# First norm's residual added by the vector engine from a token-major copy of x, with new instruction orders

## The chip, the cores and the metric

The kernel runs on the 8 cores of one Trainium2 chip. Each core has its own 4 of the 32 samples and no core waits for another. The metric is the device time of the slowest core in microseconds, as the median of several runs. Engines are called PE (matrix), DVE (vector), ACT (scalar), POOL (GpSimd) and SP (the queue that issues the DMAs here).

## What is computed

Two layers are applied to `x` (32 samples, 256 tokens, 128 features) with an adjacency code `adj` (256x256 per sample). The reference, cut to what matters here:

```
# layer 0: attention in 8 heads, values chosen by the code, then two residual norms
attn = softmax(q @ k.T / 4)
out  = sum over r of (attn * (adj == r)) @ v_r
x1 = norm(x + out @ Wo + bo) * g1 + beta1          # the first norm: the change is here
x2 = norm(x1 + gelu(x1 @ W1 + b1) @ W2 + b2) * g2 + beta2
# layer 1: two graph-attention hops, then two residual norms
h  = hop(hop(x2))      # hop: e = Wh1 + Wh2.T, leaky, masked softmax over axis 1, att @ Wh
x3 = norm(x2 + h) * g_ln1 + b_ln1
y  = norm(x3 + relu(x3 @ w_ff1 + b) @ w_ff2 + b) * g_ln2 + b_ln2
```

## The kernel before

**Work and stages.** A core holds its 4 samples (b = 0 to 3) at once. Tensors lie either feature-major (features on the partitions, 256 tokens along the row, as `x_t` comes in) or token-major (tokens on the partitions in 2 chunks c of 128, as the norms want them). Each sample goes through: projections; `scores` (PE) and `reduce_max` (DVE, L693) for the row maxima; `turn_max` and `max_copy`; `scores_t` (PE, L478, L482) and `exp_unit` (ACT, L308); `mask` (DVE, L711) and `values` (PE, L496); `spread_denominators`, `inverse_denominators`, `normalize` (DVE L770, ACT L313 and L315, DVE L776). Then come four sums in PSUM, each followed by a norm (n = 0 to 3): `attention_sum` (PE, n = 0), `ff_sum` (PE L588, n = 1 and 3) and the second `back` (n = 2). In between lie `hidden` (PE, L575) with `hidden_act` (ACT, L348), and for the two hops h `front_wh`, `front`, `edges_in` (ACT, L355), `edges` (DVE, L835 and L840), `exps` (ACT, L361), `weigh` (DVE, L848 and L851) and `back` (PE, L620 and L626).

**The residual in a sum.** `go_around(b, n)` (L532) opens each sum's bank: two PE transposes against the identity (L536) put the feature-major residual there as tokens, one bf16 matmul (L540) adds the bias, and the product is accumulated on top. For n = 0 the residual is `x_t[b]`. `statistics(b, n)` (L786, L790) reads the bank with `bn_stats` and `bn_aggr`; `inverse_std` (ACT, L319 and L322) takes the inverse root; `norm` (L797) reads the bank again and writes `unit`, which `turn` (PE, L564) turns back and `keep_turned` (ACT, L327) scales.

**What sets the order.** Each engine has one list of steps, written out by hand in its `program` (or at the end of its block), and runs it strictly in that order; a step waits on semaphores for what it needs. Eight PSUM banks are shared: three pairs take turns for `scores` and `scores_t`, so that a set of scores can't start until two earlier units of 1024 columns have been read out by `reduce_max` or `exp_unit` (`banks_free`). `gelu_table` (L338) and `exp_table` (L341) load ACT's function table between the exponentials and the gelus. After a first part common to all inputs, PE and DVE read a flag and branch; only the branch for adjacency codes 0 and 1 is run with these inputs.

**Queues.** SP issues all loads in one list (L192 to L203) and then the four stores. POOL prepares constants, the value weights, the three bias rows (`split_biases`, L231 to L239), the split maxima (`split_max`, L217 and L219) and `spread_a` (L244).

Of the kernel before, what the change touches and what calls it, by code (L numbers as in the profile page):

```python
# [6 lines left out]
F32 = mybir.dt.float32  # L7
BF16 = mybir.dt.bfloat16
I32 = mybir.dt.int32
ALU = mybir.AluOpType  # L10
# [53 lines left out]
          ("w_g", (D, 2, D), F32), ("rows", (NROWS, D), F32), ("biases", (3, 3 * D), F32)]  # L64


def build(nc, a, out):
    ctx = ExitStack()
    with ctx:
# [6 lines left out]
        def sems(name, n):  # L76
# [23 lines left out]
        w_late = sb("w_late", [128, W_END])  # L100
# [48 lines left out]
        first_in, adj_in_sem, v_in, v_rest_in, biases_in, rows_in, gw_in = (sem(n) for n in (  # L149
            "first_in", "adj_in", "v_in", "v_rest_in", "biases_in", "rows_in", "gw_in"))  # L150
# [38 lines left out]
        with nc.Block() as block:  # L189
            @block.sync  # L190
            def _(sp):
# [8 lines left out]
                sp.dma_start(gw[:, :, 0:D], a["w_g"]).then_inc(gw_in, 16)  # L200
                sp.dma_start(w_late[:, W_2:W_END], a["w_late"][:, W_2:W_END]).then_inc(late_in[1], 16)
# [8 lines left out]
            def _(pool):  # L210
# [52 lines left out]
                value_weights(); split_biases(); split_max(0); split_max(1); spread_a(); split_max(2); split_max(3)  # L263

            @block.scalar
            def _(act):
# [106 lines left out]
                exp_unit(0, 2); take_signs(); exp_unit(0, 3); max_copy(1); exp_unit(1, 0); inverse_denominators(0)  # L373
                keep_prepared(); exp_unit(1, 1); exp_unit(1, 2); inverse_std(0, 0); exp_unit(1, 3); keep_turned(0, 0)
# [18 lines left out]
            def _(pe):
# [550 lines left out]
```

## Time and profile before

| | us |
|---|---|
| median of 3 runs (120.49 to 121.13) | 120.94 |
| the profiled execution | 120.65 |
| span of its slowest core (cores 117.3 to 118.9) | 118.9 |
| outside that span | 1.75 |
| PE busy (weight loads alone) | 107.7 (81.7) |
| DVE busy | 89.7 |
| ACT busy | 81.0 |
| POOL busy | 11.7 |
| granted PE clock, mean per core | 0.983 to 0.995 |

A busy time is the time in which an instruction of that engine was running. The profile's chain of waits goes back from the last instruction to whatever released it, and so shows which engine set the time in each stretch. Matmul ends are modelled: matmuls overlap, and what a group of them really takes of PE is better read from start to start.

### The profile page before, as it was taken

To read this page: it belongs to the slowest core of one execution; us is meant where nothing else is said; L and a number is where in the kernel's file an instruction comes from. 1 tells how busy PE (TensorE), PEld (TensorE's weight loads), DVE (VectorE), ACT (ScalarE), POOL (GpSimd) and SP (SyncE) were. 2 spreads that over 40 slices of the span, in tenths; PEclk is the share of its full clock that TensorE was granted. 3 is DMA by queue.
4 is the path that set the end of the run, shared out by engine and by line. 5 is a ranking of instruction groups with operands and counts; after the bars stand their busy time and mean duration, and the time that the engine had idled before them with its cause. 6 is when DMAs were issued, how large, how long until landed. Compare 5 with 4: busy or idle time off the path is not lost.

```text
span 118.9 us, 2659 instructions; the slowest of 8 cores (117.3 to 118.9 us)
## 1 busy us (share of the span) xinstructions
PE 107.7 (91%) x1028; PEld 81.7 (69%) x1028; DVE 89.7 (75%) x246; ACT 81.0 (68%) x179; POOL 11.7 (10%) x32
## 2 busy tenths in 40 slices
PE   6999889989999999999999999999998999999900
PEld 6865465645675558657694877898867979989800
DVE  4129996999789977997994694577897868676760
ACT  4164834771395659967799959996899879278410
POOL 7179702000100001000000000000000000000000
PEclk9999999999999999999999999999999999999995
DMA  3899950000000000000000000000000000001111
GB/s 94 175 294 282 307 134 6 0 0 6 0 0 6 3 0 0 6 0 8 0 0 6 0 0 0 0 0 6 0 3 0 0 0 3 6 0 44 50 68 32
DMA packets 2422, 4.56 MB, mean 38 GB/s; under 512 B 227, under 2 KB 1766, under 8 KB 2278
## 3 DMA queue, kind: packets, MB, share of 16 engines
q1 hardware_dynamic: 2406, 4.34, 13.1%
q8 instruction: 10, 0.16, 0.6%
q14 instruction: 6, 0.05, 0.1%
HBM read 3.82 MB, written 0.52 MB: 37 GB/s over the span
## 4 chain that ended last, share of the span: by engine, by line
PE 60%; ACT 19%; DVE 13%; issue 3%; DVEq 0%
PE bank L496 9%; PE pair L478 6%; PE pair L454 6%; DVE row_max L693 5%; PE pair L588 5%; ACT hid L348 4%; PE pair L575 4%; PE bank L588 3%; PE bank L397 3%; PE bank L575 3%; ACT v_base L361 3%; ACT probs L308 3%; ACT hid L355 3%; PE pair L620 3%; DVE probs_one L711 3%
## 5 line engine op out<-in xcount | busy, mean ns | idle before, releaser
L711 DVE SCALAR_TENSOR_TENSOR probs_one<-adj_in,probs 128x1024 f32<-128x1024 int32 x16 | 19.3, 1218 | 2.8 <-ACT probs L308 2.8
L693 DVE TENSOR_REDUCE row_max<-pair 128x4 f32<-128x1024 f32 x16 | 19.1, 1218 | 2.4 <-PE pair L454 2.3
L308 ACT ACTIVATE probs<-pair 128x1024 f32<-128x1024 f32 x16 | 15.9, 1021 | 4.9 <-PE pair L482 4.9
L575 PE MATMUL pair<-heads_qk,w_late 128*128 128x256 f32 x48 | 12.1, 382 | 0.2 <-ACT heads_qk L327 0.2
L588 PE MATMUL pair<-w_late,hid 128*128 128x128 f32 x96 | 12.0, 275 | 0.0
L588 PEld LDWEIGHTS pair<-w_late,hid 128*128 128x128 f32 x96 | 11.4, 192 | 0.1
L348 ACT ACTIVATE hid<-pair,first 128x256 f32<-128x256 f32 x24 | 10.1, 488 | 1.8 <-PE pair L575 1.8
L454 PE MATMUL pair<-heads_qk 32*128 32x256 f32 x128 | 9.2, 399 | 1.6 <-DVE row_max L693 1.4
L478 PE MATMUL pair<-heads_qk 32*128 32x256 f32 x128 | 10.1, 400 | 0.4 <-ACT probs L308 0.2
L496 PE MATMUL bank<-probs,v_base 128*32 128x256 f32 x128 | 10.1, 387 | 0.0
L496 PE MATMUL bank<-probs_one,v_one 128*16 128x256 f32 x128 | 9.9, 379 | 0.0
L575 PEld LDWEIGHTS pair<-heads_qk,w_late 128*128 128x128 f32 x48 | 8.6, 190 | 1.2 <-ACT heads_qk L327 0.4
L454 PEld LDWEIGHTS pair<-heads_qk 32*128 32x128 f32 x128 | 6.0, 184 | 4.7 <-issue 2.4
L786 DVE BATCH_NORM_STATS2 stat<-pair 128x6 f32<-128x128 f32 x24 | 5.9, 287 | 3.7 <-PE pair L588 1.5
L361 ACT ACTIVATE v_base<-hid,neg_top 128x256 f32<-128x256 f32 x16 | 8.0, 504 | 0.5 <-DVE neg_top L840 0.5
L319 ACT ACTIVATE inv_std<-mean_var,eps 128x2 f32<-128x2 f32 x16 | 4.7, 292 | 5.1 <-DVE mean_var L790 4.8
L835 DVE SCALAR_TENSOR_TENSOR hid<-hid 128x256 f32<-128x256 f32 x16 | 6.1, 421 | 2.1 <-ACT hid L355 2.1
L478 PEld LDWEIGHTS pair<-heads_qk 32*128 32x128 f32 x128 | 5.3, 184 | 3.4 <-issue 2.0
L797 DVE TENSOR_SCALAR heads_qk<-pair,mean_var,inv_std 128x128 f32<-128x128 f32 x18 | 6.5, 402 | 0.7 <-ACT inv_std L322 0.7
L840 DVE CUSTOM_DVE_ANT_0 hid<-hid,hidden_bias 128x256 f32<-128x256 f32 x16 | 6.1, 420 | 0.0
L301 ACT COPY max_t<-pair 128x256 bf16<-128x256 bf16 x4 | 1.5, 372 | 6.5 <-PE pair L465 6.5
L496 PEld LDWEIGHTS bank<-probs_one,v_one 128*16 128x16 f32 x128 | 3.9, 97 | 2.8
(140 smaller groups left out, 212.6 us busy)
## 6 DMA issues: line engine op xcount, KB each, us to landing
adj_in<-in_adj_t SPq DMA_DIRECT2D x1, 1024.0 KB, 7.7
w_late<-in_w_late SPq DMA_DIRECT2D x1, 768.0 KB, 11.7
w_late<-in_w_late SPq DMA_DIRECT2D x1, 512.0 KB, 9.2
out_t<-result SPq DMA_DIRECT2D x4, 128.0 KB, 2.0
first<-in_first SPq DMA_DIRECT2D x1, 269.0 KB, 2.9
v_weights<-in_v_first SPq DMA_DIRECT2D x1, 256.0 KB, 4.7
x_rest<-in_x_t SPq DMA_DIRECT2D x1, 256.0 KB, 4.4
v_weights<-in_v_rest SPq DMA_DIRECT2D x1, 256.0 KB, 11.2
```

The source lines that it names most:

```text
L308: nc.scalar.activation(probs[:, b % 2, q, :], pair[at % 3][:].rearrange("p g i -> p (g i)"), ACT.Exp).then_inc(exp_done, 1)
L348: nc.scalar.activation(hid[b][:, c, :], (X_BANK, Y_BANK)[half][b][:, at:at + N], (ACT.Gelu, ACT.Relu)[f], bias=cols[:, col:col + 1]).then_ ...
L361: last = nc.scalar.activation(att[b][:, c, :], edge[b][:, c, :], ACT.Exp, scale=-1.0, bias=neg_top[b][:, c:c + 1], accum_out=total[b][:, c ...
L454: last = nc.tensor.matmul(banks[g][:, N * j:N * j + N], heads_qk[b][two, j, 128 * c:128 * c + 128], heads_qk[b][two, 2, :], start=True, st ...
L478: nc.tensor.matmul(banks[g][:, N * j:N * j + N], heads_qk[b][two, 2, 128 * c:128 * c + 128], heads_qk[b][two, j, :], start=True, stop=False)
L496: last = nc.tensor.matmul(PV_BANK[32 * g:32 * g + m, N * grp:N * grp + N], w, rhs, start=group_start, stop=True, skip_group_check=True)
L575: last = nc.tensor.matmul((X_BANK, Y_BANK)[half][b][:, at:at + N], (w1, wf1)[f][:, 128 * c:128 * c + 128], ff_in[b], start=True, stop=True)
L588: last = nc.tensor.matmul(X_BANK[b][:, 128 * t:128 * t + 128], hid[b][:, c, 128 * t:128 * t + 128], (w2, wf2)[f][:, c, :], start=False, st ...
L693: nc.vector.tensor_reduce(row_max[:, b % 2, c, 2 * half:2 * half + 2, :].rearrange("p g j -> p (g j)"), pair[at % 3][:].rearrange("p g (j ...
L711: nc.vector.scalar_tensor_tensor(out=heads(probs_one[:, q, :]), in0=code, scalar=1.0, in1=src, op0=ALU.is_equal, op1=ALU.mult).then_inc(ma ...
L797: last = nc.vector.tensor_scalar(unit[b][:, c, :], token_sum(b, n, c), mean_var[b][:, c, 0:1], inv_std[b][:, c:c + 1], ALU.subtract, ALU.mult)
L835: nc.vector.scalar_tensor_tensor(out=leaky[b][:, c, :], in0=edge[b][:, c, :], scalar=SLOPE, in1=edge[b][:, c, :], op0=ALU.mult, op1=ALU.ma ...
```

## The change

The input `x_tok`, the same x in token-major order (512 KB for each core), is loaded by one more DMA. For n = 0 `go_around` no longer turns `x_t[b]`; the bias matmul opens the bank. `statistics(b, 0)` first adds the bank to `x_tok[:, b]` in SBUF with one DVE instruction of 128x256, waits for it, and both `bn_stats` and `norm` then read SBUF instead of PSUM. In addition the lists of PE, DVE, ACT and POOL are in other orders.

```diff
                 sp.dma_start(gw[:, :, 0:D], a["w_g"]).then_inc(gw_in, 16)
+                sp.dma_start(x_tok[:], a["x_tok"]).then_inc(tok_in, 16)
                 sp.dma_start(w_late[:, W_2:W_END], a["w_late"][:, W_2:W_END]).then_inc(late_in[1], 16)
...
-                value_weights(); split_biases(); split_max(0); split_max(1); spread_a(); split_max(2); split_max(3)
+                value_weights(); split_max(0); spread_a(); split_biases(); split_max(1); split_max(2); split_max(3)
...
-                    at = (x_t[b], ff_in[b], hop_first[b], ff_in[b])[n]
-                    for c in range(NC):
+                    at = (None, ff_in[b], hop_first[b], ff_in[b])[n]
+                    for c in range(NC if n > 0 else 0):
...
-                            "p c d -> p (c d)"), start=False, stop=False, skip_group_check=True)
+                            "p c d -> p (c d)"), start=(n == 0), stop=False, skip_group_check=True)
...
-                    return SUM_BANK[n][b][:, 128 * c:128 * c + 128]
+                    return x_tok[:, b, c, :] if n == 0 else SUM_BANK[n][b][:, 128 * c:128 * c + 128]
...
                     dve.wait_ge(sum_mm[n], b + 1)
+                    if n == 0:
+                        if b == 0:
+                            dve.wait_ge(tok_in, 16)
+                        nc.vector.tensor_tensor(x_tok[:, b], SUM_BANK[n][b][:, 0:N].rearrange(
+                            "p (c d) -> p c d", c=NC), x_tok[:, b], ALU.add).then_inc(added, 1)
+                        dve.wait_ge(added, b + 1)
```

The orders, where the prediction speaks of them (ACT, then PE, then DVE):

```diff
-                exp_unit(0, 2); take_signs(); exp_unit(0, 3); max_copy(1); exp_unit(1, 0); inverse_denominators(0)
-                keep_prepared(); exp_unit(1, 1); exp_unit(1, 2); inverse_std(0, 0); exp_unit(1, 3); keep_turned(0, 0)
+                take_signs(); exp_unit(0, 2); exp_unit(0, 3); max_copy(1); inverse_denominators(0); keep_prepared()
+                exp_unit(1, 0); exp_unit(1, 1); exp_unit(1, 2); inverse_std(0, 0); exp_unit(1, 3); keep_turned(0, 0)
...
-                inverse_std(1, 0); exp_unit(3, 2); keep_turned(1, 0); exp_unit(3, 3); gelu_table()
-                hidden_act(1, 0, 0); edges_in(0, 0); hidden_act(1, 0, 1); exp_table(); exps(0, 0)
-                inverse_denominators(3); inverse_std(2, 0); inverse_std(1, 1); second_input(0); keep_turned(2, 0)
+                inverse_std(1, 0); exp_unit(3, 2); edges_in(0, 0); keep_turned(1, 0); exp_unit(3, 3); exps(0, 0)
+                gelu_table(); hidden_act(1, 0, 0); hidden_act(1, 0, 1); exp_table(); inverse_denominators(3)
+                inverse_std(2, 0); inverse_std(1, 1); second_input(0); keep_turned(2, 0); inverse_std(3, 0)
...
-                keep_turned(3, 1); exps(2, 0); hidden_act(0, 1, 0); exps(1, 1); edges_in(3, 0); hidden_act(0, 1, 1)
+                edges_in(3, 0); hidden_act(0, 1, 0); exps(1, 1); second_input(2); exps(3, 0); edges_in(2, 1)
+                hidden_act(0, 1, 1); second_input(3); inverse_std(1, 2); exps(2, 1); edges_in(3, 1); keep_turned(1, 2)
...
-                    scores(2, 0); more_values(more); values(0, 0, more); values(0, 1, more); scores(2, 1)
-                    values(0, 2, more); turn_max(1); values(0, 3, more); scores_t(1, 0); prepare(); scores_t(1, 1)
-                    attention_sum(0); values(1, 0, more); scores(3, 0); values(1, 1, more); turn(0, 0)
+                    make_values(3); scores_t(0, 1); more_values(more); values(0, 0, more); values(0, 1, more)
+                    scores(2, 0); values(0, 2, more); values(0, 3, more); scores(2, 1); turn_max(1); prepare()
+                    scores_t(1, 0); attention_sum(0); scores_t(1, 1); values(1, 0, more); scores(3, 0)
...
-                    attention_sum(2); hidden(1, 0, 0); front(0, 0); hidden(1, 0, 1); values(3, 1, more)
-                    values(3, 2, more); values(3, 3, more); ff_sum(1, 0, 0); ff_sum(1, 0, 1); back(0, 0)
-                    attention_sum(3); turn(2, 0); front_wh(0, 1); hidden(2, 0, 0); front(0, 1); turn(3, 0); turn(1, 1)
+                    scores_t(3, 1); front(0, 0); values(3, 0, more); turn(1, 0); values(3, 1, more); hidden(1, 0, 0)
+                    hidden(1, 0, 1); values(3, 2, more); values(3, 3, more); attention_sum(2); ff_sum(1, 0, 0)
+                    ff_sum(1, 0, 1); attention_sum(3); back(0, 0); turn(2, 0); front_wh(0, 1); hidden(2, 0, 0)
...
-                    front(3, 0); front_wh(3, 0); hidden(0, 1, 1); back(2, 0); back(1, 1); front_wh(2, 1); front(2, 1)
+                    turn(0, 2); front_wh(3, 0); front(3, 0); hidden(0, 1, 0); back(2, 0); hidden(0, 1, 1)
...
-                    ff_sum(1, 1, 1); hidden(2, 1, 0); hidden(2, 1, 1); turn(3, 2); ff_sum(2, 1, 0); hidden(3, 1, 0)
-                    ff_sum(2, 1, 1); hidden(3, 1, 1); ff_sum(3, 1, 0); ff_sum(3, 1, 1)
+                    ff_sum(1, 1, 0); hidden(2, 1, 0); back(3, 1); ff_sum(1, 1, 1); hidden(2, 1, 1); ff_sum(2, 1, 0)
+                    turn(3, 2); ff_sum(2, 1, 1); hidden(3, 1, 0); hidden(3, 1, 1); ff_sum(3, 1, 0); ff_sum(3, 1, 1)
...
-                    keep_values(1); mask(0, 0); keep_values(2); mask(0, 1); keep_values(3); mask(0, 2)
-                    keep_more_values(more); reduce_max(2, 0, 0); mask(0, 3); reduce_max(2, 0, 1); reduce_max(2, 1, 0)
-                    spread_denominators(0, more); reduce_max(2, 1, 1); mask(1, 0); normalize(0); mask(1, 1)
+                    keep_values(1); reduce_max(1, 1, 1); keep_values(2); mask(0, 0); keep_values(3); mask(0, 1)
+                    keep_more_values(more); mask(0, 2); mask(0, 3); reduce_max(2, 0, 0); reduce_max(2, 0, 1)
+                    spread_denominators(0, more); reduce_max(2, 1, 0); normalize(0); reduce_max(2, 1, 1); mask(1, 0)
```

`make_values(3)` and `scores_t(0, 1)` on PE and `reduce_max(1, 1, 1)` on DVE stood ahead of the branch before.

## Rows read from the trace of the kernel before

**Rows 1.** The page: span, and each engine's busy time.

```profile
span 118.9 us, 2659 instructions; the slowest of 8 cores (117.3 to 118.9 us)
PE 107.7 (91%) x1028; PEld 81.7 (69%) x1028; DVE 89.7 (75%) x246; ACT 81.0 (68%) x179; POOL 11.7 (10%) x32
```

**Rows 2.** Busy time by stretches of 5 us; last columns: clock, DMA share, GB/s.

```profile
10.00:15.00 5.00, 4.37 (x40) 2.81 (x40) 4.64 (x5) 3.89 (x7) 4.03 (x8) 1.00 0.98 284
25.00:30.00 5.00, 4.50 (x78) 2.30 (x69) 5.00 (x5) 1.28 (x2) 0.00 (x0) 1.00 0.02 3
40.00:45.00 5.00, 5.00 (x58) 3.09 (x54) 4.25 (x6) 3.38 (x7) 0.00 (x0) 1.00 0.00 0
75.00:80.00 5.00, 5.00 (x38) 4.67 (x37) 3.51 (x16) 4.97 (x12) 0.00 (x0) 1.00 0.00 0
100.00:105.00 5.00, 5.00 (x46) 4.94 (x45) 2.96 (x15) 2.74 (x10) 0.00 (x0) 1.00 0.02 3
```

**Rows 3.** Chain of waits, 30 to 60 us: start, length, step.

```profile
30.29 0.64 PE pair L478 x8
...
34.26 0.41 PE bank L536 x2
...
55.18 0.22 PE pair L536 x2
...
56.84 0.64 PE pair L478 x8
```

**Rows 4.** Chain of waits, 60 to 115 us.

```profile
67.06 0.53 ACT denom_r L313
...
71.79 1.28 ACT L338
...
81.65 0.44 PE bank L536 x2
...
112.74 0.51 DVE stat L786 x2
```

**Rows 5.** PE in order of time: start, length, instructions, idle time before them.

```profile
31.52 0.49 PE L636 MATMUL bank<-abc,w_late 128*128 128x128 f32 x2
...
32.80 0.71 PE L478 MATMUL pair<-heads_qk 32*128 32x256 f32 x8 [0.23 <-ACT probs L308]
...
35.70 0.64 PE L496 MATMUL bank<-probs,v_base 128*32 128x256 f32 x8
...
89.64 1.13 PE L575 MATMUL bank<-heads_qk,w_late 128*128 128x256 f32 x4 [0.56 <-ACT hid L348]
```

**Rows 6.** Instruction groups by form: busy us, mean ns of one, idle before.

```profile
L711 DVE SCALAR_TENSOR_TENSOR probs_one<-adj_in,probs 128x1024 f32<-128x1024 int32 x16 | 19.3, 1218 | 2.8 <-ACT probs L308 2.8
L361 ACT ACTIVATE v_base<-hid,neg_top 128x256 f32<-128x256 f32 x16 | 8.0, 504 | 0.5 <-DVE neg_top L840 0.5
L797 DVE TENSOR_SCALAR heads_qk<-pair,mean_var,inv_std 128x128 f32<-128x128 f32 x18 | 6.5, 402 | 0.7 <-ACT inv_std L322 0.7
L851 DVE TENSOR_SCALAR v_one<-pair,inv 128x128 f32<-128x128 f32 x12 | 3.7, 347 | 0.2
L776 DVE TENSOR_TENSOR mixed<-bank,denom_r 128x512 f32<-128x512 f32 x4 | 2.8, 692 | 0.5 <-ACT denom_r L315 0.5
L685 DVE TENSOR_TENSOR v_base<-bank,v_weights 128x256 f32<-128x256 f32 x4 | 1.7, 417 | 0.0
L851 DVE TENSOR_SCALAR v_one<-wh_all,inv 128x128 f32<-128x128 f32 x4 | 1.0, 283 | 0.1
```

**Rows 7.** SP and POOL in order of time: start, length, instructions.

```profile
4.86 1.00 SPq L201 DMA_DIRECT2D w_late<-in_w_late  x1
...
7.12 0.49 POOL L231 CAST bias_parts<-bias_rest 3x384 bf16<-3x384 f32 x1
...
13.04 0.94 POOL L239 CAST bias_rows<-bias_rest 3x384 bf16<-3x384 f32 x2
```

**Rows 8.** DMA issues: KB, us from issue to landing.

```profile
w_late<-in_w_late SPq DMA_DIRECT2D x1, 768.0 KB, 11.7
```

More of the change, by code:

```diff
@@ L657, in program @@
-                    hidden(1, 1, 1); back(2, 1); ff_sum(0, 1, 1); ff_sum(1, 1, 0); back(3, 1); turn(2, 2)
-                    ff_sum(1, 1, 1); hidden(2, 1, 0); hidden(2, 1, 1); turn(3, 2); ff_sum(2, 1, 0); hidden(3, 1, 0)
-                    ff_sum(2, 1, 1); hidden(3, 1, 1); ff_sum(3, 1, 0); ff_sum(3, 1, 1)
+                    make_values(3); scores_t(0, 1); more_values(more); values(0, 0, more); values(0, 1, more)
+                    scores(2, 0); values(0, 2, more); values(0, 3, more); scores(2, 1); turn_max(1); prepare()
@@ new lines, in program @@
+                    scores_t(1, 0); attention_sum(0); scores_t(1, 1); values(1, 0, more); scores(3, 0)
+                    values(1, 1, more); turn(0, 0); scores(3, 1); hidden(0, 0, 0); values(1, 2, more); turn_max(2)
+                    hidden(0, 0, 1); scores_t(2, 0); values(1, 3, more); ff_sum(0, 0, 0); scores_t(2, 1)
+                    ff_sum(0, 0, 1); turn_max(3); values(2, 0, more); scores_t(3, 0); values(2, 1, more)
+                    values(2, 2, more); values(2, 3, more); turn(0, 1); attention_sum(1); front_wh(0, 0)
@@ new lines, in program @@
+                    turn(2, 1); back(1, 0); front_wh(2, 0); front(2, 0); front_wh(1, 1); turn(3, 1); front(1, 1)
+                    turn(0, 2); front_wh(3, 0); front(3, 0); hidden(0, 1, 0); back(2, 0); hidden(0, 1, 1)
+                    front_wh(2, 1); front(2, 1); back(1, 1); back(3, 0); front(3, 1); front_wh(3, 1); ff_sum(0, 1, 0)
+                    turn(1, 2); back(2, 1); hidden(1, 1, 0); ff_sum(0, 1, 1); hidden(1, 1, 1); turn(2, 2)
+                    ff_sum(1, 1, 0); hidden(2, 1, 0); back(3, 1); ff_sum(1, 1, 1); hidden(2, 1, 1); ff_sum(2, 1, 0)
@@ L854, in program @@
                 def program(more):
-                    keep_values(1); mask(0, 0); keep_values(2); mask(0, 1); keep_values(3); mask(0, 2)
-                    keep_more_values(more); reduce_max(2, 0, 0); mask(0, 3); reduce_max(2, 0, 1); reduce_max(2, 1, 0)
-                    spread_denominators(0, more); reduce_max(2, 1, 1); mask(1, 0); normalize(0); mask(1, 1)
-                    statistics(0, 0); mask(1, 2); norm(0, 0); reduce_max(3, 0, 0); mask(1, 3); reduce_max(3, 0, 1)
-                    hide(); reduce_max(3, 1, 0); spread_denominators(1, more); reduce_max(3, 1, 1); mask(2, 0)
@@ L860, in program @@
-                    normalize(1); mask(2, 1); mask(2, 2); statistics(0, 1); mask(2, 3); norm(0, 1); mask(3, 0)
-                    spread_denominators(2, more); statistics(1, 0); normalize(2); keep_wh(0, 0); norm(1, 0)
-                    mask(3, 1); mask(3, 2); mask(3, 3); edges(0, 0); spread_denominators(3, more); statistics(2, 0)
-                    weigh(0, 0); normalize(3); statistics(1, 1); norm(2, 0); statistics(3, 0); norm(1, 1)
-                    keep_wh(0, 1); norm(3, 0); keep_wh(1, 0); edges(0, 1); edges(1, 0); statistics(2, 1); weigh(0, 1)
@@ L870, in program @@
-                    centre(2); finish(2); statistics(3, 3); centre(3); finish(3)
+                    keep_values(1); reduce_max(1, 1, 1); keep_values(2); mask(0, 0); keep_values(3); mask(0, 1)
+                    keep_more_values(more); mask(0, 2); mask(0, 3); reduce_max(2, 0, 0); reduce_max(2, 0, 1)
+                    spread_denominators(0, more); reduce_max(2, 1, 0); normalize(0); reduce_max(2, 1, 1); mask(1, 0)
+                    statistics(0, 0); mask(1, 1); norm(0, 0); reduce_max(3, 0, 0); hide(); mask(1, 2)
@@ new lines, in program @@
+                    reduce_max(3, 0, 1); reduce_max(3, 1, 0); mask(1, 3); reduce_max(3, 1, 1)
+                    spread_denominators(1, more); mask(2, 0); normalize(1); mask(2, 1); statistics(0, 1); mask(2, 2)
+                    mask(2, 3); norm(0, 1); mask(3, 0); mask(3, 1); spread_denominators(2, more); statistics(1, 0)
+                    keep_wh(0, 0); normalize(2); norm(1, 0); edges(0, 0); mask(3, 2); mask(3, 3); weigh(0, 0)
+                    spread_denominators(3, more); statistics(2, 0); normalize(3); norm(2, 0); statistics(1, 1)
@@ L872, in _ @@
+                    statistics(0, 3); centre(0); weigh(3, 1); statistics(3, 2); norm(3, 2); statistics(1, 3)
+                    finish(0); statistics(2, 3); centre(1); centre(2); finish(1); finish(2); statistics(3, 3)
+                    centre(3); finish(3)
                 nc.vector.memset(ones_w[:], 1.0 / D).then_inc(ones_ready, 1)
```

51 lines of the change are left out of this document (22 added, 29 removed).

## The prediction

> **What bounds the kernel now.** I read the page first: PE is busy for 91% of the span, DVE for 75%, ACT for 68% [rows 1]. That is an average over stages with different limits, so next the busy times by stretches. They show three stages: DVE is full around 25 to 30 us (5.00 of 5.00), PE around 40 to 45 with DVE and ACT short of full, ACT around 75 to 80 (4.97 of 5.00), and PE again from 100 on, where DVE and ACT work little more than half the time [rows 2]. PE "busy" also in the ACT stage only means that modelled matmuls fill the gaps, so the chain of waits decides: it runs on PE from 30.29 to past 56.84 [rows 3], but for one exponential that PE waits for until 32.80 [rows 5]; then mostly over ACT, with DVE between, until 81.65, then mostly over PE to 112.74, where only the last sample's norm and its store follow [rows 4]. The clock was 1.00, 2.4 GHz, in all these stretches, so no term for it. The tail from 112.74 to the end of the span takes 6.2 us; the last steps of each list keep the same dependences, so I leave it at that.
>
> **The transposes taken out.** In `attention_sum` two transposes stand ahead of the bias. On the chain they took 0.41 for b = 0, where PE also had to start up, and 0.22 for b = 1 [rows 3]. Those two lie in PE's own stage: 0.63 us off the path. The other two, 0.22 each by the same row, stand in the ACT stage: nothing, as ACT's table loads, exponentials and gelus hide them; with that cover gone they would give 0.44 more.
>
> **The add put in.** No row shows a DVE add of PSUM 128x256 and SBUF with a plain pattern. The nearest, `keep_values`, is the same size and the same two memories: 0.417 [rows 6]. Half of the 128x512 multiply is 0.346 [rows 6]. A fused or hidden add is excluded, since the next instruction waits for it: the ends are 0.35 and 0.50 (0.417 and a semaphore turn of under 0.1). I take 0.45, being nearest to `keep_values`, so 4 x 0.45 = 1.8 us on DVE. Given back: `norm` (0.402) now reads SBUF. The same kind of instruction in `weigh` takes 0.347 from PSUM and 0.283 from SBUF [rows 6], so 0.064 x 8 = 0.5 us. For `bn_stats` from SBUF I take no gain. Net DVE cost 1.3 us, between 0.9 (adds of 0.35) and 2.0 (0.50 and nothing back). For b = 0 and 1 it lies beside PE's work; for b = 2 and 3 it lies in the ACT stage, and there the chain does pass through `statistics(3, 0)`: 0.4 on the path.
>
> **The load.** 512 KB at 284 GB/s [rows 2] is 1.8 us. It is issued behind `gw`, so everything ahead of it lands as before. Behind it, the second half of `w_late` was issued at 4.86 [rows 7] and landed 11.7 later [rows 8], at 16.6; now at most 19.4, if the extra issue takes as long as the 1.00 of that row. Neither is wanted before `attention_sum(0)`, at 34.26 [rows 3], so it costs nothing; the cover is some 15 us.
>
> **POOL.** `split_biases` runs from 7.12 to 13.98 now [rows 7]. Behind `split_max(0)` it would start near 14.8 and end near 21.7, 10 us ahead of `attention_sum(0)`; `split_max(1)` comes at 22, `turn_max(1)` past 29. Nothing on the path.
>
> **The orders.** I set the four new lists beside each other, each step starting when its engine is free and what it waits for is done, with lengths from the trace. The result by points on the chain:
> - *`scores_t(1, 0)`*, 30.29 [rows 3]. DVE is full up to here and does the same work, but `reduce_max(2, 1, 0)`, which frees the banks, now comes behind `mask(0, 3)` and the spread: start 30.8, 0.5 late.
> - *The pair `scores_t(1, 1)` and `attention_sum(0)`*. Before, `prepare` at 31.52 stood between the two halves of the scores, PE then waited for the exponential until 32.80, and the pair ended at 35.70 [rows 5]. Now `prepare` is done ahead, ACT has `inverse_denominators(0)` ahead of `exp_unit(1, 0)`, and `attention_sum(0)` runs while that exponential does. By hand the pair ends at 34.5: 1.2 earlier, 0.4 of it the transposes.
> - *`scores_t(3, 1)`*, 56.84 [rows 3]. PE stays full; with the second pair of transposes gone it starts 1.4 to 1.8 earlier, about 55.2.
> - *Gelu table ahead of `hidden_act(2, 0, 0)`*, 71.79 [rows 4]. `exps(0, 0)`, two exponentials of 0.50 [rows 6], moves ahead of the table change of samples 0 and 1 and so out of the way of `inverse_denominators(3)`, at 67.06 [rows 4], now 65.3. But `attention_sum(2)` now stands ahead of `ff_sum(1, 0)`, PE waits about 0.9 for `normalize(3)` ahead of `attention_sum(3)`, `back(0, 0)` waits behind that, and the add of sample 3 is on the path: by hand 70.6, 1.2 earlier.
> - *`back(0, 1)`*, 81.65 [rows 4]: 80.35, 1.3 earlier.
> - *Last `ff_sum`, at 112.74* [rows 4]. PE's work from `back(0, 1)` on is the same. The wait of 0.56 before `hidden(0, 1, 1)` [rows 5] is to be filled by `back(2, 0)`, but ACT now does `edges_in(3, 0)` ahead of `hidden_act(0, 1, 0)`, and by hand PE waits about 1.2 for `weigh(2, 0)` there: 0.3 lost. End 1.0 earlier.
>
> Sum: 118.9 - 1.0 = 117.9 span, and with 1.75 outside it 119.65 for an execution like the profiled one. That one (120.65) stood 0.3 below the median of 120.94, so I forecast 119.9.
>
> **Rivals.** A measurement of this kernel tells about 0.5% from no change, 0.6 us.
> *Adds on the path (slower).* If DVE, not PE, sets the pace from `mask(1, 0)` to `norm(3, 0)`, the four adds lengthen it by the net 1.3 us, the transposes saved are only longer waits of PE, and the new orders are worth nothing: 122.2. It decides once DVE is without a pause from 33 to 60 us. Against it: DVE has 0.75 us to spare in the stretch from 40 [rows 2], and PE none. For it: DVE is full at 25 to 30. The Trainium skill, page "Perfetto Trace Analysis", section "Identifying the Most-Contended Engine", says that occupancy is a fair measure for DVE and ACT, while for PE the share of the weight loads is, and that the engine with the highest share comes first; by that rule, DVE (75%) stands above PE's weight loads (69%) and the change loads the wrong engine, so the sum would be 122.2 instead of 119.9. The chain, on PE from 32.80 to past 56.84, speaks against the rule in this stage. Chance 0.13.
> *Given back.* The gain of 1.2 to 1.8 at 56 us meets a middle stage full of ACT, and then some 31 us of PE work that the change doesn't shorten. The 0.9 wait for `normalize(3)` and the 1.2 wait for `weigh(2, 0)` could each turn out half as long again, for another 1.0 together: 120.9. For it: each engine runs strictly in its list's order, and my walk has PE waking from a wait without the start-up that the 0.41 against 0.22 shows. Chance 0.24.
> *Masks behind POOL.* `split_biases` now runs beside `mask(0, 0)`, which begins near 21.2 in my walk. Masks take 1.22 [rows 6] and casts of `split_biases` 0.49 to 0.94 [rows 7]; if a cast holds a mask up, DVE is late by up to 0.9 in the stage where it is full, and the gain goes: 120.8. No row has masks and `split_biases` together, so the trace says neither. The Trainium skill, page "SBUF — State Buffer", section "Who interferes with whom", says that a DVE instruction with two SBUF inputs, as a mask has, and a GpSimd instruction that reads SBUF exclude each other, and that the later one waits for the whole of the earlier; by it one mask would wait for at most one cast. Chance 0.05.
> *More gained.* If the waits that I put into the ACT and last stages don't come, the 1.8 at 56 us is kept, and the 0.56 before `hidden(0, 1, 1)` is filled as well: 120.94 - 2.3 = 118.6. Chance 0.10.
>
> **The numbers.** My forecast has 0.48, with a range of its own of 119.2 (the lead at 56 us is 1.8, not 1.4, and nothing is lost before `hidden(0, 1, 1)`) to 120.6 (the wait for `weigh(2, 0)` half as long again, and adds of 0.50). Faster by over 0.5%, under 120.3: 0.44 of the forecast, 0.10 of the larger gain, 0.04 of the gain given back, 0.58. Slower, above 121.5: 0.13 and 0.02 of the others. The rest, 0.27, is no change. The range that leaves out no more than 2 in 10 starts at the larger gain and takes in the gain given back: 118.6 to 121.6.
>
> **What would show it.** Right: no transposes ahead of the four attention sums; four adds of 0.35 to 0.50 and `norm` for n = 0 near 0.34; `scores_t(1, 0)` near 30.8 or later, but the pair done by 34.5; `scores_t(3, 1)` near 55.2; the third gelu table near 70.6; `back(0, 1)` near 80.4; PE waiting about 0.9 ahead of `attention_sum(3)` and about 1.2 ahead of `back(2, 0)`. Wrong: DVE without a pause from 33 to 60 with PE's waits ended by it; or the lead of 1.2 or more at 56 us lost by 82; or masks longer than 1.3 us near 21 us.

## Result and the profile after

The changed kernel takes 121.59 us in the median of 12 runs (121.24 to 122.01), the kernel before 120.48 in 12 runs beside it (120.03 to 121.13): a ratio of 1.0089 with a 95% interval of 1.0067 to 1.0110. It is slower, where I forecast faster; the profiled execution took 121.5. That 121.59 still lies inside the range that I gave, 118.6 to 121.6, is luck: the range was worked out from 120.94 for the kernel before, which came out at 120.48 here, and 1.0089 of 120.94 would be 122.0.

The page of the changed kernel: span, and each engine's busy time, to be read beside [rows 1].

```profile
span 119.6 us, 2649 instructions; the slowest of 8 cores (118.3 to 119.7 us)
PE 106.6 (89%) x1020; PEld 79.7 (67%) x1020; DVE 90.8 (76%) x250; ACT 80.9 (68%) x179; POOL 13.7 (11%) x32
```

PE does 1.1 us less and DVE 1.1 more, as planned, and the span is still longer. So the time went into waits, and the page can't say which. The costs of the instructions themselves came out as forecast. The groups by form of the changed kernel, on DVE (busy us, mean ns of one, idle before):

```profile
L804 DVE TENSOR_SCALAR heads_qk<-pair,mean_var,inv_std 128x128 f32<-128x128 f32 x12 | 4.3, 401 | 1.3 <-ACT inv_std L324 1.3
...
L804 DVE TENSOR_SCALAR heads_qk<-x_tok,mean_var,inv_std 128x128 f32<-128x128 f32 x8 | 2.4, 342 | 0.4 <-ACT inv_std L324 0.4
...
L789 DVE TENSOR_TENSOR x_tok<-pair,x_tok 128x256 f32<-128x256 f32 x3 | 1.3, 418 | 0.4 <-PE pair L557 0.3
```

The add takes 0.42, and 0.44 to 0.46 from its start to that of the next instruction (I took 0.45); `norm` takes 0.34 from SBUF against 0.40 from PSUM.

PE of the changed kernel in order of time (start, length, instructions, idle time before them and who ended it), to be read beside [rows 3 to 5]:

```profile
30.87 0.71 PE L479 MATMUL pair<-heads_qk 32*128 32x256 f32 x8 [0.38 <-DVE row_max L694]
...
34.74 0.64 PE L497 MATMUL bank<-probs,v_base 128*32 128x256 f32 x8
...
36.02 1.15 PE L455 MATMUL pair<-heads_qk 32*128 32x256 f32 x16 [0.21 <-ACT probs L310]
...
55.88 0.71 PE L479 MATMUL pair<-heads_qk 32*128 32x256 f32 x8
...
68.54 1.16 PE L557 MATMUL pair<-w_late,mixed 128*128 128x128 f32 x8 [0.64 <-DVE mixed L777]
69.53 1.03 PE L621 MATMUL bank<-v_base,v_one 128*128 128x256 f32 x4
...
81.83 0.44 PE L537 MATMUL bank<-ident,first 128*128 128x128 f32 x2
...
90.05 1.13 PE L621 MATMUL pair<-v_base,v_one 128*128 128x256 f32 x4 [0.80 <-DVE v_one L858]
...
95.38 0.70 PE L614 MATMUL pair<-heads_qk,ga 128*128 128x256 f32 x2 [0.46 <-ACT heads_qk L369]
...
98.23 0.44 PE L537 MATMUL pair<-ident,x_rest 128*128 128x128 f32 x2 [0.26 <-DVE v_one L858]
```

These are `scores_t(1, 0)`, the end of the pair (before 35.70), `scores(3, 0)`, `scores_t(3, 1)`, `attention_sum(3)` and behind it `back(0, 0)`, `back(0, 1)` (81.65), `back(2, 0)`, `front(3, 1)` and `back(2, 1)`. The chain of [rows 3] counts the two `scores_t` from 0.07 later than PE's order of time does. In order of time the kernel before has `scores_t(3, 1)` at 56.77, not 56.84, and one wait in its last stage besides the 0.56 of [rows 5], ahead of `front_wh(3, 1)`:

```profile
56.77 0.71 PE L478 MATMUL pair<-heads_qk 32*128 32x256 f32 x8
...
96.38 0.71 PE L601 MATMUL pair<-gw,heads_qk 128*128 128x130 f32 x4 [0.24 <-ACT heads_qk L367]
```

The lead, which is how much earlier than before PE reaches a step, is 0.96 at 34.74 and 0.89 at 55.88; at 81.83 it is gone. The three waits in the last stage add to 1.52 us, the two of before to 0.80.

ACT of the changed kernel in order of time, over the stretch in which the lead goes, and one line of the last stage:

```profile
56.07 0.63 ACT L315 ACTIVATE denom_r<-denom 128x512 f32<-128x512 f32 x1 [0.96 <-DVE denom L771]
...
66.47 0.63 ACT L315 ACTIVATE denom_r<-denom 128x512 f32<-128x512 f32 x1
...
69.71 0.30 ACT L321 ACTIVATE inv_std<-mean_var,eps 128x2 f32<-128x2 f32 x1 [1.53 <-DVE mean_var L797]
...
71.87 1.28 ACT L340 ACT_TABLE_LOAD   x1
...
96.24 0.51 ACT L363 ACTIVATE v_base<-hid,neg_top 128x256 f32<-128x256 f32 x1 [0.48 <-DVE neg_top L847]
```

`inverse_denominators(2)` starts at 56.07. The same step of the kernel before, in its order of time on ACT:

```profile
55.81 0.63 ACT L313 ACTIVATE denom_r<-denom 128x512 f32<-128x512 f32 x1
```

Read side by side: when PE is 0.89 ahead, at `scores_t(3, 1)`, ACT is 0.26 behind, because it has waited 0.96 for DVE. Soon after it ACT sets the time [rows 4]. DVE of the changed kernel shows why it was late there, and two lines of the last stage:

```profile
54.17 1.22 DVE L712 SCALAR_TENSOR_TENSOR probs_one<-adj_in,probs 128x1024 f32<-128x1024 int32 x1
...
55.31 0.72 DVE L771 STREAM_SHUFFLE denom<-bank 128x512 f32<-128x512 f32 x1
55.94 0.40 DVE L789 TENSOR_TENSOR x_tok<-pair,x_tok 128x256 f32<-128x256 f32 x1
...
94.09 0.49 DVE L793 BATCH_NORM_STATS2 stat<-pair 128x6 f32<-128x128 f32 x2 [0.52 <-PE pair L627]
...
113.89 0.49 DVE L793 BATCH_NORM_STATS2 stat<-pair 128x6 f32<-128x128 f32 x2 [0.43 <-PE pair L589]
```

In the new order `mask(3, 1)` (54.17) stands ahead of `spread_denominators(2)` (55.31); before, it stood behind it and four other steps. The chain of waits of the changed kernel (start, length, step) shows what that does to the path:

```profile
50.15 0.77 DVE probs_one L712
...
54.17 1.15 DVE probs_one L712
55.32 0.71 DVE denom L771
56.03 0.32 DVE x_tok L789
...
57.15 0.32 DVE wh_all L831
...
57.60 0.67 PE bank L614 x2
...
60.28 1.01 ACT probs L310
```

Before, the path ran over PE up to `scores_t(3, 1)` and past it [rows 3]. Now it leaves PE at 50.15 for DVE's masks of sample 3, `spread_denominators(2)`, the add of sample 1 and `keep_wh(0, 0)`, and comes back at 57.60 with `front(0, 0)`. So PE's lead at `scores_t(3, 1)` is no longer a lead on the path.

### The profile page after: what moved, and what is told of

Read it like the earlier page. It is cut to its first block, busy times and chain, and to the rows that moved or that the text cites. A ratio compares the mean times of both kernels' runs of the same rounds, so it can differ in the third digit from the quotient of the medians.

```text
span 119.6 us, 2649 instructions; the slowest of 8 cores (118.3 to 119.7 us)
## 1 busy us (share of the span) xinstructions
PE 106.6 (89%) x1020; PEld 79.7 (67%) x1020; DVE 90.8 (76%) x250; ACT 80.9 (68%) x179; POOL 13.7 (11%) x32
## 4 chain that ended last, share of the span: by engine, by line
PE 42%; DVE 23%; ACT 21%; DMA 5%; issue 5%; SPq 2%; DVEq 0%
DVE row_max L694 6%; DMA x_rest<-in_x_t 5%; DVE probs_one L712 5%; PE pair L479 5%; PE pair L589 4%; PE bank L497 4%; ACT hid L350 4%; ACT probs L310 4%; PE pair L455 4%; PE pair L576 4%; ACT v_base L363 3%; PE bank L589 2%; PE bank L576 2%; PE pair L627 2%; ACT L343 2%
## 5 line engine op out<-in xcount | busy, mean ns | idle before, releaser
L793 DVE BATCH_NORM_STATS2 stat<-pair 128x6 f32<-128x128 f32 x18 | 4.4, 288 | 3.7 <-PE pair L627 2.3
L497 PEld LDWEIGHTS bank<-probs,v_base 128*32 128x32 f32 x128 | 3.0, 108 | 5.1 <-issue 3.5
```

What stands on the lines that cost most here:

```text
L497: last = nc.tensor.matmul(PV_BANK[32 * g:32 * g + m, N * grp:N * grp + N], w, rhs, start=group_start, stop=True, skip_group_check=True)
```

## The experiments

**How they are read.** Four points cut an execution into stages: A, the start of `scores_t(1, 0)`; B, of `scores_t(3, 1)`; C, of the first product of `back(0, 1)`, behind its two transposes; D, of the last pair of `bn_stats`. Each length is worked out for every core from its starts in the order of time; the table has the median of the 8 cores of one profiled execution. A itself differs by up to 1 us between the cores of one execution (29.21 to 30.22 before), so a time of day on one core tells less than a length: by the medians of the table the lead at B is 0.68. B to C and C to D agree within 0.12 us between cores. Kernels with the same lists over a stretch and the same choice of add or transposes agree in it within 0.03 us, so one profiled execution tells a move of 0.1 us, which the times can't.

| kernel | A at | A to B | B to C | C to D |
|---|---|---|---|---|
| before | 29.64 | 26.55 | 25.18 | 30.82 |
| changed | 30.50 | 25.01 | 26.22 | 31.78 |
| e1, add alone | 29.16 | 26.66 | 25.81 | 30.82 |
| e2, orders alone | 30.17 | 25.32 | 26.12 | 31.78 |
| e3, first stage's orders, add | 30.46 | 25.01 | 25.80 | 30.81 |
| e4, first and middle, add | 30.36 | 25.01 | 26.23 | 30.82 |
| e5, first stage's orders, no add | 30.57 | 25.32 | 25.16 | 30.82 |
| e6, add for samples 0 and 1 | 29.94 | 26.66 | 25.58 | 30.82 |
| e7, first half of the last stage | 29.52 | 26.55 | 25.18 | 32.00 |
| e8, second half of the last stage | 29.62 | 26.55 | 25.18 | 32.49 |
| e9, moves on PE | 30.23 | 25.01 | 25.88 | 31.78 |
| e10, moves on PE, ACT, DVE | 30.38 | 25.02 | 25.89 | 32.62 |
| e11, moves on PE, ACT, DVE, no add | 30.30 | 25.32 | 25.80 | 32.33 |
| e12, first stage's orders, one add | 30.25 | 25.23 | 25.15 | 30.82 |
| e13, `mask` and `edges` moved | 30.02 | 25.01 | 25.52 | 31.34 |
| e14, `mask` and `edges` moved, no add | 30.14 | 25.33 | 25.47 | 31.65 |

### The add and the orders apart (e1, e2)

e1 has the load, the add and the missing transposes in the kernel before, whose lists stay; e2 has the new lists, and the transposes.

```diff
-                    for c in range(NC):
+                    for c in range(NC if n > 0 else 0):
...
+                        nc.vector.tensor_tensor(x_tok[:, b], SUM_BANK[n][b][:, 0:N].rearrange(
+                            "p (c d) -> p c d", c=NC), x_tok[:, b], ALU.add).then_inc(added, 1)
```

> All orders of the kernel before, with the add, the load of x_tok and the bias matmul that opens the bank. Orders theory (the loss comes from the new lists behind 57 us, the add by itself costs next to nothing): ratio 0.996 to 1.003, scores_t(3, 1) some 0.4 earlier than the 56.84 of before, back(0, 1) at 81.5 to 82.0. Adds theory (the four adds lie on the path in the ACT stage): ratio 1.005 to 1.011, back(0, 1) past 82.2.

> All new orders, with the transposes and without the add and x_tok. Orders theory: ratio 1.008 to 1.014, as slow as the changed kernel or slower, since PE has 0.6 us more to do ahead of scores_t(3, 1). Adds theory: ratio 0.996 to 1.002.

e1: 1.0048 [1.0024, 1.0072] of the time before. e2: 1.0078 [1.0051, 1.0105]. Each part alone is slower, so neither theory holds by itself; both together, at 1.0089, the intervals don't tell from the orders alone. By stages the add costs 0.63 with the old orders and 0.10 with the new ones in the middle stage; in e2, without it, the chain leaves DVE behind `spread_denominators(2)` for `inverse_denominators(2)` on ACT, and reaches `values(3, 0)` only 0.22 sooner. In the first stage the add, with the transposes gone, costs 0.11 with the old orders and gives 0.31 with the new.

Where it costs, in e1's order of time on DVE and on PE:

```profile
56.41 0.42 DVE L791 TENSOR_TENSOR x_tok<-pair,x_tok 128x256 f32<-128x256 f32 x1 [0.43 <-PE pair L558]
```

```profile
58.47 0.64 PE L498 MATMUL bank<-probs,v_base 128*32 128x256 f32 x8 [0.35 <-DVE mixed L779]
```

The add of sample 1 stands on DVE ahead of `normalize(2)`, and PE waits for that before `values(3, 0)`; in the kernel before PE had no wait there.

### Which stage's orders cost (e3, e4, e5)

Each engine's new list is put together with the old one at points up to which both have done the same steps.

```diff
 e3, e5: PE up to scores_t(3, 1), DVE up to mask(3, 0), ACT up to exp_unit(3, 2): new lists; then the old ones
 e4: PE up to ff_sum(3, 0, 1), DVE up to edges(1, 0), ACT up to the last exp_table(): new lists; then the old ones
```

> The changed kernel with new orders only up to scores_t(3, 1) on PE, mask(3, 0) on DVE and exp_unit(3, 2) on ACT (POOL's order new too), and the orders of before behind that. Orders theory: the lead of 1.0 at 56 us is kept in part, ratio 0.991 to 0.997, back(0, 1) at 80.6 to 81.3. Adds theory: the lead is lost to the adds all the same, ratio 1.000 to 1.008.

> The changed kernel with the orders of before behind ff_sum(3, 0, 1) on PE, edges(1, 0) on DVE and the second exp_table on ACT. Orders theory: back(0, 1) at 81.8 as in the changed kernel, and from there to the last norm the 31.1 us of before and not 32.1: ratio 0.999 to 1.004. Adds theory: the adds are long past in this stage and the old order of the last stage changes nothing: ratio 1.006 to 1.012.

> New orders only up to scores_t(3, 1) as in the run with the first stage new, but with the transposes of before and no add and no x_tok. If the new first orders carry the gain and the adds cost 0.6 in the ACT stage: scores_t(3, 1) as early as with the add, 25.2 us from there to back(0, 1) and not 25.8, 30.8 from there to the last statistics, ratio 0.990 to 0.995. If the first stage is faster only because the transposes are gone: scores_t(3, 1) 0.4 to 0.6 later than with the add, ratio 0.997 to 1.001.

e3: 0.9962 [0.9934, 0.9990]. e4: 0.9994 [0.9970, 1.0018]. e5: 0.9936 [0.9915, 0.9958]. The table takes the change apart: the new orders of the first stage shorten A to B by 1.23 without the add and by 1.54 together with it (and start A later, at 30.02 to 30.57 against 29.16 to 29.94), those of the middle stage cost 0.96 without the add (e2 against e5) and 0.43 on top of it (e4 against e3), those of the last 0.96. The sum for the change: A 0.68 later (medians of the kernels with either list), A to B 1.54 less, B to C 1.04 and C to D 0.96 more, 1.14 us; the times say 1.11. So 1.0089 is a gain of 0.86 in one stage and a loss in two.

### Which adds cost (e6, e12)

e6 is e1 with the add for samples 0 and 1 alone; e12 is e3 with the add for sample 0 alone.

```diff
-                    if n == 0:
+                    if n == 0 and b in ADDED:
```

> Orders of before, add for samples 0 and 1 only, transposes for samples 2 and 3. Theory that each add of samples 1 to 3 lies on the path by itself: from scores_t(3, 1) to back(0, 1) about half of the 0.64 more that four adds cost, 25.4 to 25.6 (25.17 before, 25.81 with four). Rival, that only the add of sample 3 ahead of the third gelu table matters: 25.1 to 25.25. Rival, that only statistics(1, 0) ahead of normalize(2) matters: 25.7 to 25.85.

> The new order of the first stage, the orders of before in the middle and last stages, and the add for sample 0 alone (the other three have their transposes again; the whole token-major copy is still loaded). If each add costs in the middle stage what it delays there and the one of sample 0 delays nothing, scores_t(3,1) to back(0,1) takes 25.15 to 25.2 as without adds, the last stage 30.8, and scores_t(1,0) to scores_t(3,1) 25.0 to 25.2 (25.33 without any add, 25.02 with all): 0.9915 to 0.994 of the time before, about that of the run without adds. If even one add costs its 0.45 on DVE, 25.6 and 0.996 to 0.998.

e6's middle stage takes 25.58: of the 0.63, 0.40 is the add of sample 1 (that of sample 0 lies ahead of this stage) and 0.23 those of samples 2 and 3 together, so an add costs by its place. e12 has only the add of sample 0, which delays nothing here: 25.15, as without adds, and 0.9925 [0.9898, 0.9952] of the time before (119.59 against 120.56 us). It beats both kernels; that it beats e5 too is not shown, as the intervals overlap. In the first stage it also prices the two pairs of transposes: those of sample 0 give 0.09 (25.23 against 25.32 in e5), those of sample 1 give 0.22 (25.01 in e3).

### The last stage by halves, and by single moves (e7 to e11)

e7 and e8 are the kernel before with half of the new last stage each; they join at `front(3, 1)` and `turn(1, 2)` on PE, `edges_in(3, 1)` and `keep_turned(1, 2)` on ACT, `weigh(2, 1)` on DVE.

> The kernel before with new orders from back(0, 1) to front_wh(3, 1) on PE, weigh(2, 1) on DVE and edges_in(3, 1) on ACT, old ones ahead and behind. From back(0, 1) to the last statistics, 30.82 before and 31.78 in the changed kernel. Theory that PE's wait for weigh(2, 0) behind edges_in(3, 0) and that for second_input(3) cost it: 31.3 to 31.8. Rival, that the later back(3, 1) and statistics(0, 3) ahead of weigh(3, 1) cost it: 30.7 to 31.0.

> The complement: the kernel before with new orders only behind front_wh(3, 1) on PE, weigh(2, 1) on DVE and edges_in(3, 1) on ACT. From back(0, 1) to the last statistics: theory of the first half 30.7 to 31.0, theory of the second half 31.3 to 31.8.

e7 loses 1.18, e8 1.67, more than either theory has for them, and both together only 0.96: the halves can't be priced apart. e9 to e11 each make a move or two in the changed kernel, one stage independent of the other:

```diff
 e9, PE
-attention_sum(3); back(0, 0) ... front(3, 1); front_wh(3, 1); ff_sum(0, 1, 0)
+back(0, 0); attention_sum(3) ... ff_sum(0, 1, 0); front(3, 1); front_wh(3, 1)
 e10, PE (back(0, 0) as in e9), ACT, DVE
-back(2, 0); hidden(0, 1, 1)   edges_in(3, 0); hidden_act(0, 1, 0)   norm(2, 0); statistics(1, 1)
+hidden(0, 1, 1); back(2, 0)   hidden_act(0, 1, 0); edges_in(3, 0)   statistics(1, 1); norm(2, 0)
 e11, no add; PE as e9, DVE as e10; and PE, ACT
-back(2, 1); hidden(1, 1, 0)   edges_in(3, 1); keep_turned(1, 2)
+hidden(1, 1, 0); back(2, 1)   keep_turned(1, 2); edges_in(3, 1)
```

> The changed kernel with two moves on PE: back(0,0) again ahead of attention_sum(3), and ff_sum(0,1,0) ahead of front(3,1). Read by stage lengths, median of the cores; changed kernel 26.22 from scores_t(3,1) to back(0,1), and 31.78 from back(0,1) to the last bn_stats. Middle stage, theory that PE's 0.64 wait ahead of attention_sum(3) is what holds second_input(0) and the third gelu table: the table comes 0.35 earlier, and the stage takes 25.85 to 25.95. Rival, that DVE's order (norm(2,0) ahead of statistics(1,1)) alone holds it: inverse_std(1,1) doesn't move, 26.1 to 26.25. Last stage, theory that the waits on PE add up: front(3,1)'s wait of 0.46 goes and 31.3 is left. Rival, that the chain of sample 2 through weigh(2,1) sets the time: the 0.46 comes back as a longer wait ahead of back(2,1) (0.26 now, 0.7 then), 31.7 to 31.8.

> The changed kernel with back(0,0) ahead of attention_sum(3) on PE and statistics(1,1) ahead of norm(2,0) on DVE, both as before; in the last stage hidden(0,1,1) ahead of back(2,0) on PE and hidden_act(0,1,0) ahead of edges_in(3,0) on ACT, both as before. Middle stage: if, with PE's order mended, the add of sample 3 ahead of statistics(3,0) is what comes last, this takes 25.8 to 25.95, no less than with the PE move alone; if the two orders are all of the loss, 25.2 to 25.4. Last stage: if waits on PE add up, 0.24 goes (0.80 for weigh(2,0) against 0.56 for hidden_act(0,1,0)) and 31.54 is left; if the chain of sample 2 sets it, back(2,0) starts some 0.7 later, the wait ahead of back(2,1) grows by as much, and it takes 31.9 to 32.3.

> The new orders with the transposes of before in place of the add. Middle stage: both moves of the run before (back(0,0) ahead of attention_sum(3), statistics(1,1) ahead of norm(2,0)). If the add of sample 3 was what came last there, taking it out gives 0.45: 25.3 to 25.5; if it was hidden, 25.8 to 25.95 as with it. Last stage: ff_sum(0,1,0) ahead of front(3,1), hidden(1,1,0) ahead of back(2,1) on PE, keep_turned(1,2) ahead of edges_in(3,1) on ACT, so that PE has work while weigh(2,1) is on its way. Chain of sample 2: 31.45 to 31.6, as the wait of 0.80 ahead of back(2,0) and some 0.5 ahead of hidden(1,1,0) are left; waits that add up: 31.05.

*Middle stage.* `back(0, 0)` ahead of `attention_sum(3)` gives 0.34 (26.22 to 25.88). `statistics(1, 1)` ahead of `norm(2, 0)` gives nothing on top (25.89). I expected 25.3 to 25.5 without the adds; it is 25.80 (e11), so all four together cost 0.09 there, and 0.6 of the loss was still unexplained.

*Last stage.* e9 takes away the 0.46 ahead of `front(3, 1)` and gains nothing. PE of e9 in order of time:

```profile
89.56 1.13 PE L622 MATMUL pair<-v_base,v_one 128*128 128x256 f32 x4 [0.80 <-DVE v_one L860]
...
97.74 0.44 PE L538 MATMUL pair<-ident,x_rest 128*128 128x128 f32 x2 [0.89 <-DVE v_one L860]
```

The wait for `weigh(2, 1)` ahead of `back(2, 1)` has grown from 0.26 to 0.89. e10 is worse by 0.84, beyond the 0.1 to 0.5 that the theory of sample 2 had, where the other had a gain; e11 is worse by 0.55, where a gain was expected. Waits on PE can't be taken off one by one here: one that is taken away comes back at another place. The stage follows, roughly, the sum of the waits that PE's order of time lists in it: 0.80 before, 1.52 in the changed kernel, 1.69 in e9, 1.98 in e11, 2.12 in e10.

### What is late in their place (e13, e14)

In the last stage the waits point to sample 2, and the chain of waits of the changed kernel runs over it:

```profile
94.09 0.51 DVE stat L793 x2
...
94.87 0.65 DVE hid L842 x2
...
96.24 0.72 ACT v_base L363 x3
...
97.56 0.62 DVE v_one L858 x2
...
98.23 0.44 PE pair L537 x2
```

Behind `back(2, 0)` come `edges_in(2, 1)`, then on DVE `edges(2, 1)`, `exps(2, 1)` on ACT, `weigh(2, 1)`, `back(2, 1)`. In the changed kernel `edges_in(2, 1)` is done by 93.8, but `edges(2, 1)` stands behind `statistics(1, 2)`, which waits 0.52 for `back(1, 1)` and starts at 94.09; `exps(2, 1)` can start only at 96.24. `edges(2, 1)` stood behind `statistics(1, 2)` before as well, and started even later, 13.63 us behind `back(0, 1)` against 12.96. What is new is that PE's list asks for `back(2, 1)` ahead of `hidden(1, 1, 0)`: it starts 16.40 us behind `back(0, 1)` where it was 17.44, and waits. In the middle stage the candidate is `mask(3, 1)`.

```diff
 e13, with e9's moves, and DVE
-mask(3, 1); spread_denominators(2); statistics(1, 0); keep_wh(0, 0); normalize(2); norm(1, 0); edges(0, 0)
+spread_denominators(2); statistics(1, 0); keep_wh(0, 0); normalize(2); norm(1, 0); mask(3, 1); edges(0, 0)
-statistics(1, 2); edges(2, 1); norm(1, 2); keep_wh(3, 1); weigh(2, 1); edges(3, 1); statistics(2, 2)
+edges(2, 1); statistics(1, 2); weigh(2, 1); norm(1, 2); keep_wh(3, 1); statistics(2, 2); edges(3, 1)
 ACT, PE
-inverse_std(1, 2); exps(2, 1)   turn(1, 2); back(2, 1); hidden(1, 1, 0); ff_sum(0, 1, 1)
+exps(2, 1); inverse_std(1, 2)   back(2, 1); turn(1, 2); ff_sum(0, 1, 1); hidden(1, 1, 0)
 e14: the same without the add and without e9's move of ff_sum(0, 1, 0), with e10's move on DVE
```

> The changed kernel with back(0,0) ahead of attention_sum(3), which alone made the middle stage 25.88, and with mask(3,1) moved on DVE from ahead of spread_denominators(2) to behind norm(1,0). If ACT's wait of 0.97 for spread_denominators(2) is what eats the lead, exp_unit(3,3) starts 0.5 earlier, some 3.9 after scores_t(3,1) in place of 4.4, and the stage takes 25.4 to 25.5; if the wait only moves (to PE's scores or to the later masks), 25.75 to 25.9. Last stage (31.78 in the changed kernel): edges(2,1) and exps(2,1) ahead of statistics(1,2) and inverse_std(1,2), with weigh(2,1), back(2,1) and the steps around them in the order that this asks for, and ff_sum(0,1,0) ahead of front(3,1). If the chain of sample 2 sets the time, the waits ahead of front(3,1) (0.46) and back(2,1) (0.26) both go, and 31.0 to 31.2 is left; if not, 31.7 or more.

> The new orders with the transposes of before in place of the add; back(0,0) ahead of attention_sum(3), statistics(1,1) ahead of norm(2,0), which together made the middle stage 25.80, and mask(3,1) behind norm(1,0). If ACT's wait for spread_denominators(2) eats the lead, 25.25 to 25.4 (25.17 in the kernel before); if it only moves, 25.7 to 25.8. Last stage: the same moves for edges(2,1) and exps(2,1) as in the run beside it, but front(3,1) stays right behind back(3,0), whose wait of 0.46 then remains: 31.45 to 31.6 by the chain of sample 2, 31.7 or more if it isn't what sets the time.

e13, ACT and then PE in order of time on core 1:

```profile
53.95 0.62 ACT L315 ACTIVATE denom_r<-denom 128x512 f32<-128x512 f32 x1
...
58.82 1.01 ACT L310 ACTIVATE probs<-pair 128x1024 f32<-128x1024 f32 x1
```

```profile
54.82 0.71 PE L480 MATMUL pair<-heads_qk 32*128 32x256 f32 x8
...
88.30 1.13 PE L622 MATMUL pair<-v_base,v_one 128*128 128x256 f32 x4 [0.80 <-DVE v_one L860]
...
95.46 0.44 PE L538 MATMUL pair<-ident,x_rest 128*128 128x128 f32 x2 [0.19 <-DVE v_one L860]
```

`inverse_denominators(2)` now starts 0.87 ahead of `scores_t(3, 1)` (54.82), not 0.19 behind it, and without a wait; `exp_unit(3, 3)`, the exponential at 58.82, comes 4.00 after it, where it came 4.40 after before the move. The middle stage takes 25.52: `mask(3, 1)` was worth 0.36 (e14: 0.33), and the chain runs over PE past `scores_t(3, 1)` again. In the last stage the wait of 0.46 is gone, the one ahead of `back(2, 1)` is 0.19, and 31.34 is left, a gain of 0.44 where 0.6 to 0.8 was expected; without the move of `ff_sum(0, 1, 0)` it is 31.65 (e14). All four lengths come out just outside their ranges, by 0.02 to 0.14. So this chain, with the moves around it, is the cause of about half of the 0.96: the move that gave nothing in e9 gives 0.31 once `edges(2, 1)` is early. What holds the other half, 0.52, was not settled: the waits of e13 add to 0.99 against 0.80 before, which is 0.19 of it, and the later place of `back(3, 1)` was moved by itself in no run. One execution of e13 took 119.99 us, beside one of the kernel before at 120.26; single executions differ by more than that.

## Why the prediction was wrong

By the points of the prediction, against the medians of the table:

| | forecast | measured |
|---|---|---|
| A, `scores_t(1, 0)` | 0.5 later | 0.68 later |
| A to B, `scores_t(3, 1)` | 2.15 shorter | 1.54 shorter |
| B to C, `back(0, 1)` | 0.34 longer | 1.04 longer |
| C to D, last `bn_stats` | 0.3 longer | 0.96 longer |
| sum | 1.0 earlier | 1.14 later |

Three stages missed by 0.6 to 0.7 each, all to the same side. Below, "the walk" is the hand-made schedule of the four lists from which the prediction took its points.

**Right.** `scores_t(1, 0)`: 30.8 forecast, 30.87. The pair's end: 34.5, and 34.74. The add 0.45 with its turn, and 0.44 to 0.46; `norm` 0.064 less, and 0.059 less. `bn_stats` gained nothing. The load was no bound: `x_tok` was issued at 4.9 and landed 11.5 later, and the first add starts at 34.5. DVE had pauses from 33 to 60 (busy 4.28 of 5.00 in the stretch from 45), so the rival "adds on the path" in its form, DVE full throughout, didn't come. In part it did: in the stretch from 50 DVE is busy 5.00 of 5.00, and the chain runs over it from 50.15. But the runs put that down to the place of `mask(3, 1)`, not to the adds, which cost 0.10 there.

By the Trainium skill, page "Perfetto Trace Analysis", section "Identifying the Most-Contended Engine", the engine with the highest share comes first, and so the change loads the wrong engine. With the old orders that rule has the sign right, as e1 is 0.57 us slower, but not the size, 1.3 in the rival.

**Failed: the lead at `scores_t(3, 1)`, 1.4 to 1.8 forecast, 0.89 measured.** From `scores_t(1, 0)` I had 24.4 us; it took 25.01. Taking the transposes for the add was worth 0.31, not 0.63 (e5 against e3): the 0.22 of sample 1 came as forecast, the 0.41 of sample 0 was mis-sized and gave 0.09 (e12). The other 0.3 of the 0.6 stays open; one wait of PE that the walk didn't have, 0.21 ahead of `scores(3, 0)` at 36.02, stands in e2, e3, e5 and e12 too, which have the new orders there.

**Failed: the gelu table, 1.2 earlier forecast, 0.08 later measured.** I carried the lead of PE over to ACT, as if PE still were the path at `scores_t(3, 1)`. In the new order DVE is the path from 50.15 to 57.47, and ACT from 60.28. The walk named `attention_sum(2)`, the wait for `normalize(3)` and `back(0, 0)` behind it, but not `mask(3, 1)` ahead of `spread_denominators(2)`. Of the 0.96 that the new orders cost here without the add, the runs without it give 0.32 to `back(0, 0)` with `statistics(1, 1)` (e11) and 0.33 to `mask(3, 1)` (e14); with the add the two moves give 0.34 and 0.36 (e9, e13). About 0.3 stays open (25.47 in e14 against 25.16 in e5), and 0.2 of that lies behind the third gelu table: from it to C, e14 takes 10.35 and e5 10.15. PE's wait ahead of `attention_sum(3)` was 0.64, less than the 0.9 that I had: the price lay in what stood behind it.

**Failed: the last stage, 0.3 lost forecast, 0.96 measured.** The wait ahead of `back(2, 0)` came, at 0.80 and not 1.2, but those ahead of `front(3, 1)` (0.46) and `back(2, 1)` (0.26) weren't in the walk, nor that `back(2, 1)` is asked for before `edges(2, 1)`, behind `statistics(1, 2)`, can feed it. The moves of e13 for that chain give 0.44, about half; the rest stays open.

**Also failed: the add as a term, 0.4 on the path by `statistics(3, 0)`.** The chain of the kernel before doesn't pass there, and I misread it. It goes from `normalize(3)` through `statistics(1, 1)`, `norm(2, 0)` and `turn(2, 0)`:

```profile
68.97 0.41 DVE stat L786 x2
...
69.65 0.62 DVE heads_qk L797 x2
...
70.31 0.45 PE pair L564 x2
```

`statistics(3, 0)` starts at 70.22 and is done at 71.00, and ACT takes it up at 71.25, so part of an add fits in between. With the old orders the adds of samples 2 and 3 together cost 0.23, and the costly one is sample 1's, 0.40, which I had laid beside PE's work (e6); with the new orders the four cost 0.10. The rival "given back" named the mechanism, waits that eat the lead, at 0.24; it had no change in the time, and the loss is 1.1 us.

## What to carry to other kernels

A lead on one engine is worth only what reaches the engine that bounds the next stage: read it at the step that this engine waits for, not where the leading engine is. A new order can also move the path to another engine, as `mask(3, 1)` did, and then the lead is slack. Before an operation is moved to an engine with free time, look at what stands behind it there: the same 0.42 us was free for one sample (e12) and cost 0.40 for the next (e6). Where several lists are reordered at once, cut them at points up to which both have done the same steps and time each stage by itself; here that showed a gain of 0.9 us and two losses of 1.0 behind a result of +0.9%.

## What the runs showed of the hardware

I had a mask waiting for a POOL cast as a rival. It went the other way round. POOL and then DVE of the changed kernel in order of time:

```profile
21.37 1.18 POOL L219 CAST max_parts<-row_max 128x16 bf16<-128x16 f32 x1
22.63 0.22 POOL L221 TENSOR_TENSOR max_parts<-row_max,max_parts 128x16 bf16<-128x16 f32 x1
...
33.17 0.20 POOL L219 CAST max_parts<-row_max 128x16 bf16<-128x16 f32 x1 [10.32 <-DVE row_max L694]
33.45 1.19 POOL L221 TENSOR_TENSOR max_parts<-row_max,max_parts 128x16 bf16<-128x16 f32 x1
```

```profile
21.28 1.22 DVE L712 SCALAR_TENSOR_TENSOR probs_one<-adj_in,probs 128x1024 f32<-128x1024 int32 x1
...
33.33 1.22 DVE L712 SCALAR_TENSOR_TENSOR probs_one<-adj_in,probs 128x1024 f32<-128x1024 int32 x1 [0.23 <-ACT probs L310]
```

Twice here a POOL instruction of about 0.2 us takes 1.18 or 1.19 when it starts just after a mask has begun, and ends within 0.1 us of it; the masks keep their 1.22. By the Trainium skill, page "SBUF — State Buffer", section "Who interferes with whom", the later of two such instructions waits for the whole of the earlier. These rows agree with it. Here the delayed instruction wasn't on the chain of waits.
